# Eighteen runs of three tiles instead of seventeen, and a1 copies moved from VectorE to GpSimd

### What is the reference?

```python
h = jnp.maximum(_layernorm(x, axis=-1), 0.0)          # x: 8192 x 128, float32
x = x + (1.0 - ALPHA) * (adj @ h) + ALPHA * L0_gnn_h  # adj: 8192 x 8192, ALPHA = 0.1
```

### What was edited?

The 64 tiles are divided into 10 plain tiles and 18 runs of three. In ten runs (`POOLED`) GpSimd makes a1 of the run's first tile from `adj`, and ScalarE a1 of the other two; VectorE makes no copies. In six runs (`TWO`) VectorE makes a2 of two tiles and GpSimd of one; in the others it stays one and two. The runs start at `FIRST = 12` in the first block. As 18 is divisible by both slot counts, slots no longer alternate between odd and even blocks. The buffer `early_h` and its waits are arranged anew.

```diff
-PLAIN = (0, 4, 8, 12, 19, 32, 33, 34, 38, 42, 49, 53, 57)
+PLAIN = (0, 4, 11, 18, 25, 32, 39, 43, 50, 54)
+PLAIN_AHEAD = (1, 1, 0, 1, 0, 1, 0, 1, 0, 1, 0, 1, 1, 0, 1, 1, 0, 0)
-PLAIN_AHEAD = (1, 1, 1, 1, 0, 1, 1, 1, 0, 1, 1, 1, 0, 1, 1, 1, 0)
-FIRST = 11
-COPIED = (2, 4, 6, 8, 10, 12, 14)
-EARLY_AT = (0, 6, 12, 19, 27, 0, 7, 13)
-EARLY = 31
-BASE_AT = (11, 13)
+FIRST = 12
+POOLED = (3, 4, 6, 7, 9, 11, 12, 13, 15, 17)
+TWO = (4, 6, 10, 11, 15, 16)
+EARLY_AT = (0, 6, 13, 20, 0, 6, 13, 19)
+EARLY_FREE = (0, 0, 0, 0, 2, 4, 6, 8)
+EARLY = 27
+BASE_AT = (13, 15)
...
         @block.gpsimd
+            def leading_part(c):
+
+                nc.gpsimd.tensor_scalar(a1_sb[:, c % PARTS, 0:1, :], adj_of(c, 0, 1), BELOW, 1.0,
+                                        ALU.mult, ALU.mult).then_inc(a1_pool, 1)
+
+            def trailing_parts(i, c):
+
+                n, t0 = chunk(i, c), 2 if c in TWO else 1
...
+                if c + 1 in POOLED:
+                    landed(i, c + 1)
...
-                nc.gpsimd.tensor_tensor(a2_sb[:, s, 1:WIDE, :], adj_of(c, 1),
-                                        a1_sb[:, c % PARTS, 1:WIDE, :].bitcast(F32), ALU.subtract).then_inc(a2_pool, 1)
+                nc.gpsimd.tensor_tensor(a2_sb[:, c % SLOTS, t0:WIDE, :], adj_of(c, t0),
+                                        a1_sb[:, c % PARTS, t0:WIDE, :].bitcast(F32),
+                                        ALU.subtract).then_inc(a2_pool, 1)
+                if c + 1 in POOLED:
+                    leading_part(c + 1)
...
         @block.tensor
-                for t in (1, 2, 0):
-                    if t == 0 and c in COPIED:
-                        pe.wait_ge(a1_copied, copies(i, c) + 1)
+                for t in reversed(range(WIDE)):
+                    if t == 0 and c in POOLED:
+                        pe.wait_ge(a1_pool, pooled(i, c) + 1)
...
         @block.scalar
-                t0 = 1 if c in COPIED else 0
+                t0 = 1 if c in POOLED else 0
...
         @block.vector
-                if c in COPIED:
-                    if reused(i, c, PARTS):
-                        dve.wait_ge(a1_used, a1_free(i, c))
-                    nc.vector.tensor_copy(a1_sb[:, c % PARTS, 0:1, :], lead_of(s, 0, 1).bitcast(F32)).then_inc(a1_copied, 1)
                 if reused(i, c):
                     dve.wait_ge(a2_used, n - SLOTS + 1)
-                nc.vector.tensor_tensor(a2_sb[:, s, 0:1, :], adj_of(c, 0, 1), lead_of(s, 0, 1).bitcast(F32),
-                                        ALU.subtract).then_inc(a2_dve, 1)
+                t1 = 2 if c in TWO else 1
+                nc.vector.tensor_tensor(a2_sb[:, c % SLOTS, 0:t1, :], adj_of(c, 0, t1),
+                                        lead_of(c, 0, t1).bitcast(F32), ALU.subtract).then_inc(a2_dve, 1)
```

More of the change, by code:

```diff
@@ L64, in last_chunk @@
 def last_chunk(u):
-    return max(min(c for c in range(CHUNKS) if k in SPLIT[c * WIDE:(c + 1) * WIDE] or
+    return max(min(c for c in range(CHUNKS) if first_tile(c) <= k < first_tile(c) + WIDE or
                    k in [PLAIN[p] for n in range(c + 1) for p in plains_ahead(n)])
@@ L80, in gnn_layer, with pooled @@
     assert F == P and UNITS * TILES_U == KT == len(PLAIN) + N_SPLIT and BLOCKS * BT == KT and UNITS % RING == 0
-    assert TILES_G == 2 * TILES_U == 2 * BT and BLOCKS % 2 == 0 and N_SPLIT == CHUNKS * WIDE
-    assert all(first_tile(c) + 2 == SPLIT[c * WIDE + 2] for c in range(CHUNKS)) and sum(PLAIN_AHEAD) == len(PLAIN)
-    assert all(first_tile(c) // (RING * TILES_U) == (first_tile(c) + 2) // (RING * TILES_U) for c in range(CHUNKS))
+    assert TILES_G == 2 * TILES_U == 2 * BT and CHUNKS % SLOTS == CHUNKS % PARTS == 0
+    assert SPLIT == tuple(k for c in range(CHUNKS) for k in range(first_tile(c), first_tile(c) + WIDE))
+    assert all(first_tile(c) // (RING * TILES_U) == (first_tile(c) + WIDE - 1) // (RING * TILES_U)
+               for c in range(CHUNKS)) and sum(PLAIN_AHEAD) == len(PLAIN)
     def chunk(i, c):
         return (i - 1) * CHUNKS + (CHUNKS - FIRST + c)
-    def slot(odd, c):
-        return (c + odd + FIRST) % SLOTS
     def reused(i, c, slots=SLOTS):
         return not (isinstance(i, int) and i == 0 and c < FIRST + slots)
[L97 to L109, removed]
+    def pooled(i, c):
+        late = sum(n >= FIRST for n in POOLED)
+        return (i - 1) * len(POOLED) + (late + sum(n < c for n in POOLED))
     def unit_landed(i, u):
@@ L174, in unsplit_of, with adj_of, lead_of @@
             return early_h[:, EARLY_AT[g]:EARLY_AT[g] + SPLIT_AT[g + 1] - SPLIT_AT[g], :]
-        def adj_of(c, t0=0, t1=WIDE):
+        def adj_of(c, t0=0, t1=None):
             at = first_tile(c) % (RING * TILES_U)
-            return adj_sb[:, at + t0:at + t1, :]
-        def lead_of(s, t0=0, t1=WIDE):
-            return lead[:, s * WIDE + t0:s * WIDE + t1, :]
+            return adj_sb[:, at + t0:at + (WIDE if t1 is None else t1), :]
+        def lead_of(c, t0=0, t1=None):
+            at = c % SLOTS * WIDE
+            return lead[:, at + t0:at + (WIDE if t1 is None else t1), :]
         begin_loaded = sem("begin_loaded")
@@ L204, in gnn_layer @@
         a1_ready = sem("a1_ready")
-        a1_copied = sem("a1_copied")
+        a1_pool = sem("a1_pool")
         a1_used = sem("a1_used")
@@ L286, in scaled_cross_h, with landed @@
                 nc.gpsimd.tensor_scalar(part, part.bitcast(F32), HALF, 1.0, ALU.mult, ALU.mult).then_inc(h_split, 1)
-            def trailing_parts(i, odd, c):
-                s, n = slot(odd, c), chunk(i, c)
+            def landed(i, c):
+                u = first_tile(c) // TILES_U
+                pool.wait_ge(adj_loaded[u % RING], unit_landed(i, u))
+            def leading_part(c):
[3 more added lines that the diff above has]
+                n, t0 = chunk(i, c), 2 if c in TWO else 1
                 base_at = BASE_AT[isinstance(i, int) and i == 0]
+                if c + 1 in POOLED:
+                    landed(i, c + 1)
                 if c == base_at:
@@ L305, in trailing_parts @@
                                             ALU.add).then_inc(base_summed, 1)
-            def whole_block(i, odd):
-                for c in range(CHUNKS):
-                    trailing_parts(i, odd, c)
             for g in range(GROUPS):
                 scaled_cross_h(g)
+            if FIRST in POOLED:
+                landed(0, FIRST)
+                leading_part(FIRST)
             for c in range(FIRST, CHUNKS):
[L315 to L319, removed]
+                trailing_parts(0, c)
+            with pool.Fori(1, BLOCKS) as i:
+                for c in range(CHUNKS):
+                    trailing_parts(i, c)
         @block.tensor
@@ L349, in plain_product, with cross_products, leading_products, trailing_products @@
                                  start=(p == 0), stop=False)
-            def cross_products(i, odd, c):
+            def cross_products(i, c):
                 pe.wait_ge(d_ready, chunk(i, c) + 1)
                 for t in range(WIDE):
-                    mm = nc.tensor.matmul(large[:, :], e_sb[:, c * WIDE + t, :], d_sb[:, slot(odd, c), t, :],
+                    mm = nc.tensor.matmul(large[:, :], e_sb[:, c * WIDE + t, :], d_sb[:, c % SLOTS, t, :],
                                           start=False, stop=(c == CHUNKS - 1 and t == WIDE - 1))
                 mm.then_inc(d_used, 1)
-            def leading_products(i, odd, c, first):
+            def leading_products(i, c, first):
                 pe.wait_ge(a1_ready, chunk(i, c) + 1)
-                for t in (1, 2, 0):
-                    if t == 0 and c in COPIED:
-                        pe.wait_ge(a1_copied, copies(i, c) + 1)
+                for t in reversed(range(WIDE)):
+                    if t == 0 and c in POOLED:
+                        pe.wait_ge(a1_pool, pooled(i, c) + 1)
                     mm = nc.tensor.matmul(small[:, :], h1_sb[:, c * WIDE + t, :], a1_sb[:, c % PARTS, t, :],
-                                          start=(first and t == 1), stop=False)
+                                          start=(first and t == WIDE - 1), stop=False)
                 mm.then_inc(a1_used, 1)
-            def trailing_products(i, odd, c):
+            def trailing_products(i, c):
                 pe.wait_ge(a2_dve, chunk(i, c) + 1)
@@ L373, in trailing_products @@
                 for t in range(WIDE):
-                    mm = nc.tensor.matmul(small[:, :], h2_sb[:, c * WIDE + t, :], a2_sb[:, slot(odd, c), t, :],
+                    mm = nc.tensor.matmul(small[:, :], h2_sb[:, c * WIDE + t, :], a2_sb[:, c % SLOTS, t, :],
                                           start=False, stop=(c == CHUNKS - 1 and t == WIDE - 1))
@@ L381, in warm @@
                     nc.tensor.matmul(small[:, 0:P], identity[:, :], identity[:, :], start=True, stop=True)
[L383 to L394, removed]
             pe.wait_ge(identity_ready, 1)
@@ L410, in _ @@
             for c in range(FIRST, CHUNKS):
-                g = SPLIT[c * WIDE + WIDE - 1] // TILES_G
```

(53 more changed lines are left out.)

### Where does the old version spend its time?

One profiled execution on the slowest core, in us unless ns is written; L12 is line 12 of the kernel. 1 busy time (PEld: TensorE's weight loads), 2 busy tenths in 40 slices (PEclk: granted clock), 3 DMA queues, 4 the chain that ended last, 5 costly groups with the idle time before them and its releaser, 6 DMA issues.

```text
span 770.2 us, 11232 instructions
## 1 busy us (share of the span) xinstructions
PE 763.1 (99%) x2923; PEld 543.1 (71%) x2923; DVE 723.2 (94%) x840; ACT 710.1 (92%) x604; POOL 660.7 (86%) x307
## 2 busy tenths in 40 slices
PE   8999999999999999999999999999999999999998
PEld 5556777777777777777777777777777777777775
DVE  6988999999999999999999899999999999999996
ACT  4899989989899898989989899898999989899894
POOL 0249899998999899898998999899898999999987
PEclk9999999999999999999999999999999999999999
DMA  8999999999999999999999999999999999999990
GB/s 359 418 418 390 349 418 342 404 368 365 398 341 421 368 371 375 365 411 359 388 379 357 409 336 417 367 369 385 357 420 351 388 382 354 411 337 414 371 364 27
DMA packets 45230, 285.40 MB, mean 371 GB/s; under 512 B 5152, under 2 KB 5152, under 8 KB 12448
## 3 DMA queue, kind: packets, MB, share of 16 engines
q1 hardware_dynamic: 45072, 285.23, 95.4%
q10 hardware_dynamic: 144, 0.00, 0.0%
HBM read 281.02 MB, written 4.19 MB: 370 GB/s over the span
## 4 chain that ended last, share of the span: by engine, by line
PE 97%; DMA 1%; issue 1%; POOL 1%; SPq 0%; DVE 0%; DVEq 0%; POOLq 0%
PE large L355 23%; PE small L374 23%; PE small L365 23%; PE large L348 22%; PE large L339 4%; DMA room<-x_t 1%; PE lead L331 1%; POOL a_sb L297 0%; POOL room L304 0%; SPq L230 0%; DVE room L575 0%; POOL room L300 0%; SPq L226 0%; SPq L248 0%; SPq L247 0%
## 5 line engine op out<-in xcount | busy, mean ns | idle before, releaser
L297 POOL TENSOR_TENSOR a_sb<-adj_sb,a_sb 128x1024 fp32r<-128x1024 f32 x261 | 623.7, 2410 | 58.8 <-PE small L374 30.7
L584 DVE SCALAR_TENSOR_TENSOR d_sb<-lead,adj_sb 128x1536 fp32r<-128x1536 f32 x261 | 457.6, 1753 | 21.7 <-PE large L355 21.6
L471 ACT ACTIVATE lead<-adj_sb 128x1536 fp32r<-128x1536 f32 x261 | 375.9, 1440 | 5.2 <-DVE a_sb L594 5.2
L476 ACT ACTIVATE a_sb<-adj_sb 128x1536 fp32r<-128x1536 f32 (+1 forms) x261 | 339.6, 1301 | 30.1 <-PE small L365 28.7
L355 PE MATMUL large<-d_sb,e_sb 128*128 128x512 f32 x783 | 304.6, 497 | 0.0
L355 PEld LDWEIGHTS large<-d_sb,e_sb 128*128 128x128 f32 x783 | 147.2, 188 | 113.2 <-issue 95.7
L374 PE MATMUL small<-a_sb,h_sb 128*128 128x512 f32 x783 | 222.5, 392 | 0.8 <-POOL a_sb L297 0.7
L365 PE MATMUL small<-a_sb,h_sb 128*128 128x512 f32 x783 | 221.8, 392 | 0.0
L348 PE MATMUL large<-adj_sb,plain_h 128*128 128x512 f32 x396 | 201.8, 591 | 0.0
L594 DVE TENSOR_TENSOR a_sb<-adj_sb,lead 128x512 fp32r<-128x512 f32 x261 | 176.9, 678 | 0.0
L374 PEld LDWEIGHTS small<-a_sb,h_sb 128*128 128x128 f32 x783 | 146.6, 188 | 35.5 <-issue 2.3
(11 more groups left out here) (30 smaller groups left out, 100.1 us busy)
## 6 DMA issues: line engine op xcount, KB each, us to landing
adj_sb<-adj_t SPq DMA_DIRECT2D x256, 1024.0 KB, 6.9
room<-x_t SPq DMA_DIRECT2D x18, 256.0 KB, 5.8
room<-h_t SPq DMA_DIRECT2D x16, 256.0 KB, 5.6
out_t<-room SPq DMA_DIRECT2D x16, 256.0 KB, 5.6
room<-x_t SPq DMA_DIRECT2D x7, 512.0 KB, 13.4
touch<-adj_t ACTq DMA_DIRECT2D x1, 2.0 KB, 3.2
```

The lines of the kernel that those rows point to most:

```text
L297: nc.gpsimd.tensor_tensor(a2_sb[:, s, 1:WIDE, :], adj_of(c, 1), a1_sb[:, c % PARTS, 1:WIDE, :].bitcast(F32), ALU.subtract).then_inc(a2_poo ...
L471: nc.scalar.activation(lead_of(s), adj_of(c), ACT.Copy, scale=BELOW).then_inc(lead_ready, 1)
L476: nc.scalar.activation(a1_sb[:, c % PARTS, t0:WIDE, :], adj_of(c, t0), ACT.Copy, scale=BELOW).then_inc(a1_ready, 1)
L584: nc.vector.scalar_tensor_tensor(d_sb[:, s, :, :], lead_of(s).bitcast(F32), 1.0 + 1.0 / HALF, adj_of(c), ALU.mult, ALU.subtract).then_inc( ...
```

### How fast was the old version?

| | before |
|---|---|
| time, median of 3 (lowest to highest) | 771.53 us (771.44 to 772.54) |
| profiled execution: its time, its span | 772.44 us, 770.2 us |
| TensorE matmul busy | 763.1 us (99%) |
| VectorE busy | 723.2 us (94%) |
| ScalarE busy | 710.1 us (92%) |
| GpSimd busy | 660.7 us (86%) |
| HBM traffic over the span | 370 GB/s |
| granted TensorE clock | 1.000 |

### Did it help?

The kernel needs nearly the same time, 0.32% less.

The changed kernel takes 769.64 us (median of 14, 768.84 to 770.44) against 772.1 us (also median of 14) for the kernel before: a ratio of 0.9968, 95% interval 0.996 to 0.9976. It is faster by about 2.5 us, where 8 us were forecast. (One profiled execution of it spans 767.9 us.)

The account below looks back on a forecast made before the run. TensorE was taken to bound the steady part: 0.62 us less a block, 9.3 us over 15 blocks, gives 762.2 us alone. About 1.3 us of new waits make the forecast 763.5 us, range 761.3 to 769.

Parts of the forecast that it names:

- TensorE's saving of 0.62 us a block: Steady blocks: one more run replaces three plain tiles, 46.4 to 45.8 us a block, 9.3 us over 15 blocks.
- The first block even: First block: it gains one early tile and loses one plain tile later, so its time stays the same.
- VectorE at 45.1 us a block and ScalarE at 45.4, close but not binding: Full blocks: both engines' work, summed from starts, comes within 0.4 to 0.7 us of TensorE with two slots between.
- GpSimd, busy 86% before, swaps six of its tiles for ten cheaper scalings and keeps some room: GpSimd's work: six tiles exchanged for ten cheaper scalings, claimed to leave some room; no time per block given.
- About 1.3 us of new waits in all: Allowance for new waits, with VectorE and ScalarE close behind TensorE: about 1.3 us added to the whole time.
- The strongest way to the other side: Near the block's end VectorE misses the two-slot handover, TensorE stalls; over 0.7 us a block gives 773 us; slower: chance 0.11.

Follow-up runs that it names:

- run 17: Not a follow-up: a run of three tiles in each block. Handing its scaling to ScalarE, against the changed kernel, measured 763.12 us, ratio 0.9881.
- run 13: Not a follow-up: a run of three tiles in each block. Base operations two runs earlier, against the changed kernel, delayed its a2; measured 781.06 us.
- run 12: Not a follow-up: a run of three tiles in each block. Handing its scaling to ScalarE, against the changed kernel, measured 769.46 us, ratio 0.9964.

### Why was the prediction wrong?

The main cause: GpSimd, which now makes a1 of ten first tiles by a scaling and has one run more to make a2 for by a subtraction, became the engine with no time to spare. In the kernel after it works 46.28 us from one block's scaling to the same one of the next without a wait, and the block is 46.33 us long on average, where TensorE needs 45.8. With half of each scaling left out the kernel took 762.24 us; with one scaling (run 17's) handed to ScalarE and nothing left out, 763.12 us; as changed, 769.64 us.

Point by point:

- TensorE's saving of 0.62 us a block, three plain tiles at 0.89 us against one run at 2.05, and so 762.2 us by TensorE alone: right. With GpSimd relieved by half of each scaling the block is 45.86 us and the time 762.24 us.
- The first block even: right in its outcome; the first addition of `large` moved from 68.3 to 68.1 us. The reason given, an early tile more and a plain tile less, was not tested, and TensorE also waited for GpSimd's a2 in that block (0.89 us once after the change, 0.32 and 0.42 us before).
- VectorE at 45.1 us a block and ScalarE at 45.4, close but not binding: borne out. Leaving an estimated 3.2 us a block of VectorE's work out changed nothing (769.49 us), and with run 17's scaling added ScalarE was busy for 93.31 of 93.50 us in the kernel of 763.12 us.
- "GpSimd, busy 86% before, swaps six of its tiles for ten cheaper scalings and keeps some room": this step failed. It was the one engine whose work was not added up. By starts, a block now has 12 subtractions of two tiles at 2.37 us, 6 of one tile at 1.26, 11 scalings (with the base's) at 0.83 and one addition at 1.25: 28.4 + 7.6 + 9.1 + 1.3 = 46.4 us, above TensorE's 45.8.
- Three things hid this. The 86% is a share of the whole span, with a first block in which GpSimd does little; in full blocks it was busy for 85.40 of 93.50 us, 91%. The swap leaves out the eighteenth run, which brings GpSimd one more subtraction of 2.37 us. And a scaling costs 0.83 us, not the 0.62 us of its record; at 0.62 the sum would be 44.1 us. Without the eighteenth run's subtraction it would be 44.0 us.
- "About 1.3 us of new waits in all", at handovers of VectorE and ScalarE: mis-sized, and on the wrong engines. TensorE lost 0.48 us a block, at a2 of runs 15 and 17, or about 7 us over 15 blocks. With GpSimd relieved, the 762.24 us leave next to nothing for VectorE and ScalarE.
- The strongest way to the other side, VectorE late with a2 of runs 15 and 16 so that TensorE stalls and the time comes to 773 us, had the place right, the block's end, and the engine wrong: TensorE waited there for GpSimd's a2, not for VectorE's.

The price of a scaling stood in the trace of the kernel before, at the one scaling a block that GpSimd had then (L300 there; L297 is the subtraction):

```profile
330.07 2.40 POOL L297 TENSOR_TENSOR a_sb<-adj_sb,a_sb 128x1024 fp32r<-128x1024 f32 x1 [0.20 <-PE small L374]
332.55 0.62 POOL L300 TENSOR_SCALAR room<-room 128x512 f32<-128x512 f32 x1
333.25 2.40 POOL L297 TENSOR_TENSOR a_sb<-adj_sb,a_sb 128x1024 fp32r<-128x1024 f32 x1
```

From 330.07 to 333.25 are 3.18 us, 0.81 more than the 2.37 that the second subtraction takes to the next start (335.62). The difference to the record is the time around a scaling: the next operation starts 0.70 us after a scaling of 0.62 us, and the scaling starts some 0.08 us after the subtraction ahead of it has ended, while records of subtractions in a row overlap a little.

The sum alone does not settle the length of a block either. With the base operations two runs earlier and no work added, the kernel took 781.06 us, because GpSimd's a2 of run 13 came over 1 us late. With the scaling of run 12 handed to ScalarE, GpSimd had 0.8 us less to do, but waited 0.83 us for ScalarE's longer a1, and the time stayed at 769.46 us. Other places for the ten scalings were not tried; as long as each costs 0.83 us, GpSimd's sum stays at some 46.3 us a block wherever they stand.

The Trainium skill, "GPSIMD Engine Reference", section 4.1 (Engine selection), says that GpSimd takes about twice VectorE's time for elementwise work with two inputs and is roughly at line rate with one. The trace agrees on the first: 2.37 us for two tiles of a2 on GpSimd against 1.13 us from start to start on VectorE. The nearest to the second are records of 0.62 us for GpSimd's scaling of one tile and 0.68 us for VectorE's copy of one in the kernel before. Section 2.1 (Instruction dispatch) of that page of the Trainium skill puts the dispatch at tens of cycles for every instruction; the traces here show a gap, some 0.08 us, only next to a scaling, also between two scalings in a row (286.50 to 287.20 with the base operations two runs earlier), and none between subtractions.

### What carries over to other kernels?

When work is moved onto an engine, add up that engine's whole order of work by the distance of starts, also if its busy share looks low: 86% busy over the whole span was 91% in full blocks, and a short operation can cost more than its record. Count what an added run brings to every engine. With all engines within 3% of each other and two slots between them, look for the closed loop that has no wait in it, and take work out of that loop; here the same work taken out elsewhere (run 12 instead of run 17) only moved the wait. A busy share of 99% on TensorE can hide stalls (here 0.48 us of a block of 46.3), so read the distances of its starts.

### What did the runs show of the hardware that was not expected?

On GpSimd, a scaling between two subtractions costs 0.83 us, 0.21 us more than its record of 0.62; two scalings in a row start 0.70 us apart. Half the columns still take 0.41 us. After a wait as short as 0.05 us TensorE's three products took 0.77 us to the next start instead of 0.69 (296.47 to 297.24).
